# Causal mask of nine diagonal tiles moved from a matmul of its own into spare rows of the position product

## The edit

For nine diagonal pieces (the first three of chunks 1 to 3) the mask matmul goes. The fifth product runs over 116 rows for 68: rows 68 to 115 hold, on the key side, -1e30 where a key lies behind a query of the core, and on the query side a mark of one for the query tile and query that the row belongs to. GpSimd makes the marks at the start and fills the key side (and the ones of chunks 1 to 3) in four calls after pieces 1, 2, 4 and 6, each over 64 rows x 3 chunks x 128 keys; ScalarE copies the marks into `q_hi_max` after pieces 1, 6 and 9. `key_index` gets a buffer of its own. VectorE's fill of ones shrinks from 2,048 to 512 columns.

```diff
@@ -91,6 +91,10 @@
 SUMS_EACH, SUMS_BETWEEN = 4, 3
 SAME = CH // H
 
+GROUPS = QT - 1
+MARKED = ONES0 + QT + GROUPS * RUN
+MASK_ROWS_AT = {1: 0, 2: 1, 4: 2, 6: 3}
+MARKS_AT = {1: 1, 6: 2, 9: 3}
 HIGH_AT = {4: (1, 1), 5: (2, 0), 8: (2, 1), 11: (3, 0), 14: (3, 1)}
 LOW_AT = {3: (1, 0), 5: (1, 1), 8: (2, 0), 10: (2, 1), 14: (3, 0), 17: (3, 1)}
 LOGITS_AT, CHOICE_AT, GAP_AT, WEIGHTS_AT, TURN_WEIGHTS_AT = 32, 33, 34, 35, 36
@@ -153,7 +157,8 @@
 
         part_max, max_cols = sb("part_max", [P, NQ, QT, NQ]), sb("max_cols", [P, NQ, ONES0 + QT])
         probs = sb("probs", [P, PROB_BUFS, CH])
-        key_index = over("key_index", [P, P], "probs", I32)
+        key_index = sb("key_index", [P, P], I32)
+        marks = sb("marks", [P, QT, P])
         probs_hi = sb("probs_hi", [P, HIGH_BUFS, CH], F32R)
         probs_lo = sb("probs_lo", [P, PROB_BUFS, CH], F32R)
         prob_sums = sb("prob_sums", [P, HALVES, H, PER_HALF, W])
@@ -185,7 +190,8 @@
         gate_half, gate_sums, gate = sb("gate_half", [P, 1]), sb("gate_sums", [P, 3, HALVES]), sb("gate", [P, HALVES])
         zeros = sb("zeros", [P, CH], BF16)
 
-        last_key, diagonal = (consts := sb("consts", [P, 1 + RUN]))[:, 0:1], consts[:, 1:]
+        last_key, diagonal = (consts := sb("consts", [P, 1 + RUN + QT + 1]))[:, 0:1], consts[:, 1:1 + RUN]
+        row_starts, row_value = consts[:, 1 + RUN:1 + RUN + QT], consts[:, 1 + RUN + QT:]
         gate_w, cols, rows = sb("gate_w", [P, NX]), sb("cols", [P, NB + 3]), sb("rows", [P, N_ROWS])
 
 
@@ -209,7 +215,7 @@
         names = """loaded_query loaded_query_rest loaded_wk loaded_keys_0 loaded_keys_1 loaded_keys_2 loaded_keys_3
             loaded_rows_0 loaded_rows_1 loaded_rows_2 loaded_rows_3 loaded_out_weights loaded_query_rows loaded_masks
             loaded_gens loaded_small loaded_ffn
-            zeros_made constants_made keys_counted masks_made cleared q_projected q_ready q_high_ready q_beside_ready q_low_ready a_projected
+            zeros_made marks_made marks_placed mask_rows_made constants_made keys_counted masks_made cleared q_projected q_ready q_high_ready q_beside_ready q_low_ready a_projected
             a_high_ready a_low_ready w_out_made w_out_taken x_high_ready x_low_ready pos_high_ready pos_low_ready
             rows_high_ready rows_low_ready max_scores_ready part_max_ready max_ready max_turned max_placed
             scores_ready probs_ready probs_high_ready probs_low_ready pieces_multiplied sums_added sums_turned
@@ -319,6 +325,7 @@
             pool.wait_ge(S["constants_made"], 1)
             pool.affine_select(out=ident[:], in_=ident[:], compare_op=ALU.not_equal, fill=1.0, base=0,
                                pattern=[[-1, P]], channel_multiplier=1).then_inc(S["constants_made"], 1)
+            pool.memset(marks[:], 0.0).then_inc(S["marks_made"], 1)
             pool.iota(key_index[:], pattern=[[1, P]], base=0, channel_multiplier=0).then_inc(S["keys_counted"], 1)
             pool.wait_ge(S["constants_made"], 2)
 
@@ -329,11 +336,23 @@
             pool.tensor_copy(ident_b[:], ident[:]).then_inc(S["masks_made"], 1)
             pool.wait_ge(S["constants_made"], MADE_BEFORE)
             pool.wait_ge(S["masks_made"], 1)
+            pool.wait_ge(S["marks_made"], 1)
+
+            pool.affine_select(out=marks[:].rearrange("p r (h w) -> p r h w", w=RUN), in_=marks[:].rearrange("p r (h w) -> p r h w", w=RUN), compare_op=ALU.not_equal, fill=1.0,
+                               base=-(ONES0 + QT), pattern=[[-RUN, QT], [0, H], [-1, RUN]], channel_multiplier=1).then_inc(S["marks_made"], 1)
             pool.affine_select(out=before[:], in_=before[:], compare_op=ALU.is_gt, fill=0.0, base=0,
                                pattern=[[1, NX], [-1, NX]], channel_multiplier=0).then_inc(S["constants_made"], 1)
 
             def lower(dst, src, high, signal):
                 pool.tensor_tensor(dst, src, high, ALU.subtract).then_inc(S[signal], 1)
+
+            def mask_rows(b, n):
+
+                pool.wait_ge(S["probs_low_ready"], n + 1)
+                own = pos_lo[ONES0:P, CH:].rearrange("p (c b k) -> p c b k", c=NQ - 1, b=QT)[:, :, b, :]
+                pool.tensor_scalar(own, key_index[ONES0:P, :].unsqueeze(1).to_broadcast([P - ONES0, NQ - 1, P]),
+                                   row_starts[ONES0:P, b:b + 1], row_value[ONES0:P, :], ALU.is_gt, ALU.mult).then_inc(S["mask_rows_made"], 1)
+                pool.wait_ge(S["mask_rows_made"], b + 1)
 
             def keys_low(c):
                 cs = slice(c * CH, (c + 1) * CH)
@@ -365,6 +384,8 @@
 
                     pool.wait_ge(S["pieces_multiplied"], n - PROB_BUFS + 1)
                 lower(probs_lo[:, n % PROB_BUFS, cols_of], probs[:, n % PROB_BUFS, cols_of], probs_hi[:, n % HIGH_BUFS, cols_of], "probs_low_ready")
+                if n in MASK_ROWS_AT:
+                    mask_rows(MASK_ROWS_AT[n], n)
                 if n in LOW_AT:
                     c, of_rows = LOW_AT[n]
                     (rows_low if of_rows else keys_low)(c)
@@ -391,6 +412,11 @@
             def low_rows_high(t):
                 act.wait_ge(S["q_ready"], 2 * (t + 1))
                 high(q_hi_lo[0:D, quarters(t)], q[0:D, quarters(t)], "q_beside_ready")
+
+            def place_marks(c):
+                act.wait_ge(S["marks_made"], 2)
+                act.wait_ge(S["q_low_ready"], c // PER_HALF + 1)
+                high(q_hi_max[ONES0:P, c], marks[ONES0:P], "marks_placed")
 
             def scores_side_high(t):
                 for s in range(2):
@@ -465,6 +491,8 @@
                     act.wait_ge(S["pieces_multiplied"], n - HIGH_BUFS + 1)
                 act.activation(probs_hi[:, n % HIGH_BUFS, cols_of], scores[:, n % SCORE_BANKS, cols_of], ACT.Exp,
                                scale=D ** -0.5).then_inc(S["probs_high_ready"], 1)
+                if n in MARKS_AT:
+                    place_marks(MARKS_AT[n])
                 if n in HIGH_AT:
                     c, of_rows = HIGH_AT[n]
                     (rows_high if of_rows else keys_high)(c)
@@ -511,7 +539,7 @@
             dve.memset(max_cols[:], 0.0).then_inc(S["cleared"], 1)
             dve.memset(mask[:, 0:CH - P], 0.0).then_inc(S["cleared"], 1)
 
-            dve.memset(pos_lo[ONES0:ONES0 + QT, :].bitcast(F32), 1.0).then_inc(S["cleared"], 1)
+            dve.memset(pos_lo[ONES0:ONES0 + QT, 0:CH].bitcast(F32), 1.0).then_inc(S["cleared"], 1)
 
             def queries(t):
                 for s in range(2):
@@ -547,6 +575,8 @@
                                   negate=True).then_inc(S["max_ready"], 1)
                 dve.wait_ge(S["max_turned"], c + 1)
                 dve.wait_ge(S["q_low_ready"], c // PER_HALF + 1)
+                if c:
+                    dve.wait_ge(S["marks_placed"], c)
                 own = slice(ONES0, ONES0 + QT)
                 dve.tensor_tensor(q_hi_max[own, c], max_ps[own, 0, 0:P].unsqueeze(1).to_broadcast([QT, QT, P]),
                                   ident[own, own].unsqueeze(2).to_broadcast([QT, QT, P]), ALU.mult).then_inc(S["max_placed"], 1)
@@ -865,18 +895,23 @@
                 into = scores[:, n % SCORE_BANKS, 0:CH - P * before]
                 ks = slice(i * P, (i + 1) * P)
                 own = (slice(None), c, slice(before, QT))
-                ones_too = slice(0, ONES0 + QT)
                 diag = i // QT == c
+                marked = diag and c > 0 and before < GROUPS
+                ones_too = slice(0, MARKED if marked else ONES0 + QT)
+                if marked:
+                    pe.wait_ge(S["mask_rows_made"], QT)
                 pe.matmul(into, xt_hi[:, ks], a_hi[own], start=True, stop=False)
                 pe.matmul(into, xt_hi[:, ks], a_lo[own], start=False, stop=False)
                 pe.matmul(into, xt_lo[:, ks], a_hi[own], start=False, stop=False)
                 pe.matmul(into, pos_hi[:, ks], q_hi_lo[own], start=False, stop=False)
-                if diag:
+                if diag and not marked:
                     pe.wait_ge(S["masks_made"], 3)
                     pe.matmul(scores[:, n % SCORE_BANKS, 0:P], ident_b[:], diagonal_b[:].rearrange("p h w -> p (h w)"), start=False, stop=False)
                 if n == START[c]:
                     pe.wait_ge(S["max_placed"], c + 1)
                     pe.wait_ge(S["cleared"], 4)
+                if i >= QT:
+                    pe.wait_ge(S["mask_rows_made"], QT)
                 pe.matmul(into, pos_lo[ones_too, ks], q_hi_max[(ones_too,) + own[1:]], start=False, stop=True).then_inc(S["scores_ready"], 1)
 
             def multiply_piece(n):
@@ -1169,6 +1204,15 @@
     return np.concatenate([w[:, :HB], w[:, HB:]], axis=0)
 
 
+def mark_columns(core):
+
+    row = np.arange(P)[:, None]
+    group, of_query = (row - ONES0 - QT) // RUN, (row - ONES0 - QT) % RUN
+    starts = np.where((row >= ONES0 + QT) & (group == np.arange(QT)[None, :]), core * RUN + of_query, 2 * P)
+    is_one = (row >= ONES0) & (row < ONES0 + QT)
+    return np.where(is_one, -1, starts), np.where(is_one, 1.0, NEG)
```

(5 more changed lines are left out.)

## What the kernel has to compute

```python
q = q + pe[None, None]
k = k + pe[None, None]
causal = jnp.tril(jnp.ones((T, T), dtype=bool))
scores = jnp.einsum('bhtd,bhsd->bhts', q, k) / jnp.sqrt(D)
scores = jnp.where(causal[None, None], scores, -jnp.inf)
probs = jax.nn.softmax(scores, axis=-1)
attn = jnp.einsum('bhts,bhsd->bhtd', probs, v)
```

## The kernel as it stood

| what | us |
|---|---|
| median of 3 runs (lowest to highest) | 151.72 (151.71 to 151.84) |
| the profiled execution's own time | 151.76 |
| its span on the slowest core (core 6) | 150.0 |
| TensorE busy in the span | 135.9 (91%) |
| VectorE busy | 110.4 (74%) |
| ScalarE busy | 71.3 (48%) |
| GpSimd busy | 70.3 (47%) |
| TensorE busy from 30 to 40, 40 to 50, 50 to 60 us | 9.68, 9.65, 10.00 |
| VectorE busy in the same three | 9.42, 7.82, 7.35 |
| waits of ScalarE for the scores' last product, 20 to 125 us | 51.4 |
| GpSimd's own entries from 23.76 to 38.42 us, summed | 9.3 |

### Profiler output for the unedited kernel

One profiled execution on the slowest core, in us unless ns is written; L12 is line 12 of the kernel. 1 busy time (PEld: TensorE's weight loads), 2 busy tenths in 40 slices (PEclk: granted clock), 3 DMA queues, 4 the chain that ended last, 5 costly groups with the idle time before them and its releaser, 6 DMA issues.

```text
span 150.0 us, 2559 instructions; the slowest of 8 cores (148.8 to 150.0 us)
## 1 busy us (share of the span) xinstructions
PE 135.9 (91%) x836; PEld 114.5 (76%) x836; DVE 110.4 (74%) x283; ACT 71.3 (48%) x167; POOL 70.3 (47%) x68
## 2 busy tenths in 40 slices
PE   6979688999999999999999999999999999989710
PEld 2568457778888888888887899888888899789700
DVE  6189568898986848888968834879999523993983
ACT  3038842558442365453643517255653549538210
POOL 7119664838449834683744524476765450000000
PEclk9999999999999999999999999999999999999996
DMA  3989999820000000000000000000000000000001
GB/s 97 249 113 263 377 239 251 305 94 0 0 4 0 2 0 7 0 0 0 0 4 0 0 0 0 2 4 0 0 0 0 0 4 0 0 7 2 0 0 35
DMA packets 3625, 7.73 MB, mean 52 GB/s; under 512 B 790, under 2 KB 1308, under 8 KB 3612
## 3 DMA queue, kind: packets, MB, share of 16 engines
q1 hardware_dynamic: 3612, 7.57, 18.0%
HBM read 7.43 MB, written 0.13 MB: 50 GB/s over the span
## 4 chain that ended last, share of the span: by engine, by line
PE 80%; DVE 14%; issue 4%; DVEq 0%; ACT 0%
PE ps L880 6%; PE ps L870 5%; PE ps L872 5%; PE ps L873 5%; PE ps L871 5%; PE ps L848 5%; PE ps L896 5%; PE ps L893 5%; PE ps L894 5%; PE ps L967 5%; PE ps L849 4%; PE ps L949 4%; PE ps L929 3%; PE ps L814 3%; PE ps L923 2%
## 5 line engine op out<-in xcount | busy, mean ns | idle before, releaser
L336 POOL TENSOR_TENSOR probs_lo<-probs,probs_hi 128x512 fp32r<-128x512 f32 (+3 forms) x40 | 46.9, 1173 | 44.3 <-ACT probs_hi L466 38.3
L462 ACT ACTIVATE probs<-ps 128x512 f32<-128x512 f32 (+3 forms) x40 | 21.4, 536 | 52.1 <-PE ps L880 52.0
L582 DVE TENSOR_TENSOR prob_sums<-prob_sums,probs 128x512 f32<-128x512 f32 (+3 forms) x36 | 33.0, 918 | 6.0 <-ACT probs L462 5.1
L466 ACT ACTIVATE probs_hi<-ps 128x512 fp32r<-128x512 f32 (+3 forms) x40 | 21.2, 529 | 0.0
L541 DVE TENSOR_REDUCE part_max<-ps 128x1 f32<-128x512 f32 x24 | 15.5, 685 | 6.9 <-PE ps L849 6.7
L893 PE MATMUL ps<-probs_hi,xr_hi 128*128 128x512 f32 (+3 forms) x40 | 16.1, 403 | 0.0
L848 PE MATMUL ps<-xt_hi,a_hi 128*128 128x512 f32 (+3 forms) x40 | 14.7, 372 | 1.4 <-DVE part_max L541 1.1
L880 PE MATMUL ps<-q_hi_max,pos_lo 68*128 68x512 f32 (+3 forms) x40 | 15.8, 394 | 0.0
L870 PE MATMUL ps<-a_hi,xt_hi 128*128 128x512 f32 (+3 forms) x40 | 15.7, 393 | 0.0
L872 PE MATMUL ps<-a_hi,xt_lo 128*128 128x512 f32 (+3 forms) x40 | 14.6, 366 | 0.0
L896 PE MATMUL ps<-probs_lo,xr_hi 128*128 128x512 f32 (+3 forms) x40 | 14.6, 365 | 0.0
(11 more groups left out here) (174 smaller groups left out, 270.6 us busy)
## 6 DMA issues: line engine op xcount, KB each, us to landing
keys<-in_keys SPq DMA_DIRECT2D x4, 512.0 KB, 10.5
w_ffn<-in_ew SPq DMA_DIRECT2D x2, 768.0 KB, 14.2
x_rows<-in_x_rows SPq DMA_DIRECT2D x4, 256.0 KB, 11.1
query_side<-in_query_side SPq DMA_DIRECT2D x1, 512.0 KB, 5.0
w_ffn<-in_aw SPq DMA_DIRECT2D x2, 256.0 KB, 10.3
wq_rest<-in_wq_rest SPq DMA_DIRECT2D x1, 256.0 KB, 5.3
wk<-in_wk SPq DMA_DIRECT2D x1, 256.0 KB, 5.6
gens<-in_gens SPq DMA_DIRECT2D x1, 256.0 KB, 11.3
```

What stands on the lines that cost most here:

```text
L336: pool.tensor_tensor(dst, src, high, ALU.subtract).then_inc(S[signal], 1)
L582: dve.tensor_tensor(sums, sums, new, ALU.add).then_inc(S["sums_added"], 1)
```

## On the chip

The edit cost 1.1% of the run time.

The kernel with the change takes 153.44 us (153.37 to 153.56 in four runs) against 151.72 us before: a ratio of 1.0112, 95% interval 1.0096 to 1.0128. It is slower by 1.1%, and outside the forecast range.

The account below looks back on a forecast made before the run. The prediction took TensorE to set the pace through the pieces. From 151.72 us it took 1.1 us for removed matmuls and added 0.2 us for VectorE's stretching: 150.8 us, range 150.1 to 152.4 us in 8 of 10.

Parts of the forecast that it names:

- Nine removed mask matmuls give 1.1 us: On TensorE, first three diagonal pieces of the last three chunks: each mask matmul removed saves 0.12 us, nine 1.1 us.
- The wider product, the marks and ScalarE's copies cost nothing: Last product on TensorE has the same columns; GpSimd's marks fall in idle time, ScalarE's copies in its waits: no cost.
- A fill takes 1.8 us: On GpSimd, each 64 x 384 row fill takes 1.8 us, four 7.2 us, from 0.72 us for 128 columns on core 5.
- The last fill ends near 40.3 us, so TensorE does not wait at piece 8: GpSimd's fills start at 23.76 and, with 9.3 us of subtractions, end before TensorE needs all four at 41.34: no wait.
- VectorE's stretching costs 0.2 us: VectorE's sums, on the chain there, stretch when GpSimd runs beside them; 0.2 us was charged.
- The strongest way to slower: GpSimd fills take 3.2 us each, the last ends near 46, TensorE stands 4.7 us: about 155 us; slower overall 0.19.

## Looking back

### Why the prediction was wrong

The forecast was 150.8 us (150.1 to 152.4); the kernel took 153.44. The main cause is the four row fills on GpSimd, placed between the pieces. From the start of piece 4 to that of piece 39 (a piece is one pair of a query chunk and a key tile) the kernel takes 96.29 us with them. With the fills left out, and with them the mask of the nine tiles, it takes 94.95, as another meeting of GpSimd and VectorE then comes about; with one subtraction of GpSimd moved to take that away too, it takes 93.96. That is 2.33 us, and the whole kernels differ by about as much (153.44 and 151.08 us). With the mask whole but all fills at the start, the pieces take 94.04 us.

- *Nine removed mask matmuls give 1.1 us.* The mechanism held, the size was 0.78 us (94.74 us in the kernel before to 93.96), or 0.70 with the fills at the start. Seven of the nine diagonal pieces gave 0.11 to 0.14 us each, about the 0.12 that was forecast. But piece 20 gave nothing (why is not shown), and piece 10 took 3.09 us for 2.95: there TensorE waits 0.60 us for VectorE's maxima in place of 0.35, so time saved ahead of it is partly waited away.
- *The wider product, the marks and ScalarE's copies cost nothing.* No run shows a cost: with all of them in place and the fills gone, and one subtraction moved, the kernel took 151.08 us, 0.6 us under 151.69 for the kernel before.
- *A fill takes 1.8 us.* Right for a fill that nothing delays: 1.65 us twice, and 1.89 beside a copy of VectorE. The core on which the like operation on 128 columns took 0.72 us gave the true price, not the one on which it took 1.20.
- *The last fill ends near 40.3 us, so TensorE does not wait at piece 8.* This step failed. It ended at 42.62 us, and TensorE stood 0.7 us at the start of piece 8. The sum had taken GpSimd's operations at the durations they have when nothing is in their way. The four fills took 8.2 us in place of 7.2, as the third took 3.01 under VectorE's series; the subtractions among them took 10.0 in place of 9.3; and some 0.5 us lie in small gaps around the fills. With the fills going into a tile nobody waits for, pieces 4 to 39 took 95.56 us: the wait is 96.29 - 95.56 = 0.73 us of the loss.
- *VectorE's stretching costs 0.2 us.* This step failed by the most. The same run, which has the fills and no wait for them, lies 95.56 - 93.96 = 1.60 us over the kernel without fills and that other meeting. Piece 6 is 1.2 us longer. Here the fills, which stretch no sum themselves, had made the subtractions behind them late: one of them stopped a VectorE operation of 0.42 us for 1.51, the next, 1.7 us later in its piece than in the kernel before, the first operation of VectorE's series for 1.77 us in place of 0.69, and TensorE waited 0.82 us for the maxima that stood behind these. Piece 10 is 1.0 us longer, as a sum of VectorE took 2.25 us; it was passed over by a subtraction, and why this comes only in the kernels with fills or memsets between the pieces is not shown. Piece 4 is 0.7 us shorter, by luck: the second fill pushed a subtraction off the very sum (256 columns, 1.45 us before, 0.44 now) from which the stretching had been read. The prediction had seen the stretching, but charged it as a small tax. Where a subtraction and a sum meet it is all or nothing: the one that comes second waits until the other engine's is done, and from 30 to 40 us VectorE was 94% busy in the kernel before and had nowhere to put such a wait.
- *The strongest way to slower.* It was a wait of 4.7 us for the last fill because each fill takes 3.2 us. The wait came, at 0.7 us; the price did not: one fill took 3.01 us, under VectorE's series, the others 1.65 to 1.89.

The Trainium skill, page "SBUF — State Buffer", section "Who interferes with whom", says that a VectorE instruction with two SBUF inputs contends with a GpSimd instruction that reads SBUF, and not with one that only writes it, and that issue order decides who blocks. The subtractions agree: whichever of a subtraction and a sum began first, the other waited (the sum 1.57 us for 0.56, or the subtraction 1.60 for 1.28), and beside a memset on GpSimd a two-input sum takes its usual 0.28 us. The sum of 2.25 us does not: it began at 48.61 and yet stood behind a subtraction that began at 49.31. The fills agree in one direction only: the third took 3.01 us under VectorE's series, but two-input sums that began 0.5 and 1.2 us into a fill took their usual 0.44 and 0.68 us, and here the measurement decides. The same section has copies and tensor_scalar in VectorE's two-port modes contend with GpSimd; with memsets for fills a copy took 1.58 us for 0.42, while beside a fill it kept its 0.42.

What stays open, beside the passing over at piece 10: without fills, GpSimd began the subtraction of piece 10 at 0.13 us after ScalarE's exponential, and with the fills moved to the start at 0.46 us after it, though ScalarE ended at the same place in the piece. These 0.3 us decided who came first at piece 11 (2.55 or 1.63 us). What made them is not shown. Nor was the full change run with its fills at other places between the pieces, or with the subtraction moved.

### What to carry to other kernels

An idle share of GpSimd is not room for work if VectorE beside it is full. An added GpSimd operation may stop nobody itself and still cost, as every GpSimd operation queued behind it moves onto other VectorE operations: lay out where those land, price each meeting by the whole length of the operation in front, and look at who waits for VectorE. Put such work where VectorE has slack or where nothing waits for it, and check that the place does not hold back something else, as the fills at the start held back the first matmul of the pieces by 0.5 to 0.9 us against the other kernels. A run with the work going to a tile that nobody reads tells what it does to the other engines (1.6 us here) from the wait for the result (0.7 us).

### What the runs showed of the hardware

Who starts first by 0.1 us decides a microsecond: with VectorE's sum ahead by 0.11 us (kernel before) GpSimd's subtraction took 1.60 us and cost nothing; with GpSimd ahead by 0.12 us (fills left out) the sum took 1.57 us in place of 0.56 and piece 11 0.97 us more. A waiting VectorE operation can also be passed over: with the full change a sum that began at 48.61 us came behind a GpSimd operation that ended at 49.34 and behind the next one, which ended at 50.31. With the fills left out, and the sum and the subtraction in front of it within 0.1 us of the same places, the sum went ahead of the next one and took 1.26 us. A fill (64 x 384 from an int32 row) beside VectorE's two-input sums did not lengthen them (0.44 us for 256 columns, 0.68 for 512), but took 3.01 us for 1.65 under VectorE's series. A weight of 116 rows in place of 68 took TensorE no longer: 0.39 us for 512 columns either way.
